# Sixteen-head attention before a coupling net, a state-space block and experts: front in another order on two queues, turns through the score banks, value products in half pieces

## What was changed

- Front: the first layer's modulation weights are loaded first and the second's behind the projection weights; the identity comes between the two halves of x. The query and key parts of the first sequence go to DRAM ahead of the work on the second sequence. The rows of the first two heads' pair are loaded part by part as each part has landed, keys on SyncE's queue and queries on ScalarE's; the other half follows on SyncE's. The first leg takes its heads in the order 0, 2, 1, 3, so that the first eight tiles need only the first half. The first three row-maximum tiles come between the projections of chunks 2 and 3. The spreading of the modulation input goes from VectorE to GpSimd, the fills of the value columns go behind.
- Turns: the turn of the maxima and that of the results take a bank of the three score banks. ScalarE copies both out; VectorE keeps the reciprocal (now from SBUF) and GpSimd divides. The row maxima keep their two pairs for themselves.
- Value products: each group of four matmuls of 512 columns becomes two groups of four of 256 columns, placed apart in four strings, one for each quarter of a leg.

```diff
-        for l in range(2):
-            ac.dma_start(self.cT[l][:], A[f"cT{l}"]).then_inc(*self.in_c[l].up(16))
-            ac.dma_start(self.wmod[l][:], A[f"L{l}_wmod"]).then_inc(*self.in_c[l].up(16))
+        self.ac_load_modulation(0)
         for b in range(NB):
             sp.dma_start(self.X[:, b * TB:(b + 1) * TB, :],
                          A["L0_attn_x"][b].rearrange("(k p) d -> p k d", p=P)).then_inc(*self.in_x[b].up(16))
-        sp.dma_start(self.ident[:], A["k_ident"]).then_inc(*self.in_k.up(16))
+            if b == 0:
+                sp.dma_start(self.ident[:], A["k_ident"]).then_inc(*self.in_k.up(16))
...
+            self.ac_load_modulation(1)
...
+            back = [sb(f"av_tok{s}", [P, CH]) for s in range(2)]
...
+            def load_first(engine, rows, side, part):
+                engine.wait_ge(*to_dram[0][part].at())
+                for i, p in enumerate((Q_ROWS, K_PARTS)[side]):
+                    if p == part:
+                        engine.dma_start(rows[8 * i:8 * i + 8, 0:2], quads[side, 0, :, 0, part].rearrange(
+                            "s d t -> d s t")).then_inc(*first_half.up(16))
...
+            def score_bank():
+                u = len(read)
+                return u % 3, read[u - 3] if u > 2 else (exped.sem, 0)
...
+            def tile_of(leg, k):
+                return ((0, 2, 1, 3)[k // 4], k % 4) if leg == 0 else (k // 8 * 2 + k % 2, k % 8 // 2)
...
+            def pe_max_score(leg, k, half):
+                t = NU * leg + k
+                j, qt = tile_of(leg, k)
+                s, row = head_rows(leg, j)
+                if half == 0:
+                    if t == 0:
+                        pe.wait_ge(*first_half.at())
+                    elif k == (0 if leg else 8):
+                        pe.wait_ge(*loaded_at[leg // 2])
+                    wait_from(pe, max_read.sem, t - 1)
+                mm = pe.matmul(mps[:, t % 2 * 2 + half, :], qp[row:row + KR, s, leg % 2, qt * P:(qt + 1) * P],
+                               kp[row:row + KR, s, half * CH:(half + 1) * CH], start=True, stop=True)
+                if half:
+                    mm.then_inc(*max_mm.up())
...
+            def pe_max_turn(leg, bank, free):
+                pe.wait_ge(split.sem, 4 * leg + 4)
+                wait_from(pe, *free)
+                pe.transpose(eps[:, bank, 0:64].bitcast(BF16)[0:3 * NU, :],
+                             ms[leg % 2][:].rearrange("p h a k -> p (h a k)"), self.identb[:]).then_inc(*max_turned.up())
+            def ac_max_turn(leg, bank):
+                ac.wait_ge(max_turned.sem, leg + 1)
+                wait_from(ac, max_in[leg % 2].sem, 64 * (leg // 2))
+                ac.activation(mt[leg % 2][:], eps[:, bank, 0:64].bitcast(BF16)[0:3 * NU, :], ACT.Copy).then_inc(
+                    *turn_read.up())
...
+            def pe_out(leg, bank, free):
+                pe.wait_ge(av_out.sem, leg + 1)
+                wait_from(pe, *free)
+                for k in range(4):
+                    mm = pe.transpose(eps[:, bank, k * P:(k + 1) * P], ot[leg % 2][:, k * P:(k + 1) * P],
+                                      self.ident[:])
+                mm.then_inc(*out_mm.up())
+            def ac_out(leg, bank):
+                ac.wait_ge(out_mm.sem, leg + 1)
+                wait_from(ac, divided.sem, leg - 1)
+                ac.activation(back[leg % 2][:], eps[:, bank, :], ACT.Copy).then_inc(*res_out.up())
+            def ve_recip(leg):
+                ve.wait_ge(res_out.sem, leg + 1)
+                wait_from(ve, divided.sem, leg - 1)
+                ve.reciprocal(rc[leg % 2][:], back[leg % 2][:].rearrange("p (k j c) -> p k j c", k=4, j=4)[
+                    :, :, :, HD]).then_inc(*recips.up())
+            def po_divide(leg):
+                h, qh = leg // 2 * 4, leg % 2
+                po.wait_ge(recips.sem, leg + 1)
+                po.tensor_tensor(
+                    ox[:, h:h + 4, 4 * qh:4 * qh + 4, :].rearrange("p j k d -> p k j d"),
+                    back[leg % 2][:].rearrange("p (k j c) -> p k j c", k=4, j=4)[:, :, :, 0:HD],
+                    rc[leg % 2][:][:, :, :, None].to_broadcast([P, 4, 4, HD]), ALU.mult).then_inc(*divided.up())
...
+            def max_turn(leg):
+                bank, free = score_bank()
+                pe_max_turn(leg, bank, free)
+                ac_max_turn(leg, bank)
+                sp_max_turn(leg)
+                read.append(turn_read.at())
+            def results(leg):
+                bank, free = score_bank()
+                pe_out(leg, bank, free)
+                ac_out(leg, bank)
+                read.append(res_out.at())
+            def divide(leg):
+                ve_recip(leg)
+                po_divide(leg)
...
+            def score(e):
+                if e < 32 * NLEG:
+                    bank, free = score_bank()
+                    pe_score(e // 32, e % 32, bank, free)
+                    ac_exp(e // 32, e % 32, bank)
+                    read.append(exped.at())
...
+            def pe_av(leg, kt, half):
+                a, quad = 8 * leg + kt, leg // 2
+                qs = slice(half * CH // 2, (half + 1) * CH // 2)
+                if kt == half == 0:
+                    pe.wait_ge(v_put.sem, 4 * quad + 4)
+                    wait_from(pe, av_out.sem, leg)
+                pe.wait_ge(exped.sem, 4 * a + 4)
+                for j in range(4):
+                    mm = pe.matmul(avp[32 * j:32 * j + 32, qs], va[quad % 2][:, j, kt, :], pt[a % 4][:, j, qs],
+                                   start=(kt == half == 0), stop=(kt == TB - 1), skip_group_check=True)
+                if half:
+                    mm.then_inc(*av_mm.up())
...
+            def ahead(v):
+                max_score(2 * v)
+                max_score(2 * v + 1)
+                if v % 2 == 0 and 2 <= v < 18:
+                    rows_in[(v - 2) // 8].append(self.mod_row((v - 2) // 8, (v // 2 - 1) % 4))
+                if v == 17:
+                    self.ve_mod_cols(1, self.pe_mod_cols(1))
+                if v == NU + 2:
+                    for m in ring.out():
+                        pe.wait_ge(*m)
+                    max_turn(0)
+                    for half in range(2):
+                        sp_load(1, half)
...
-                    if c % 2:
-                        sp_parts_out(c // 2)
-                    if c == 1:
-                        sp.wait_ge(*early_rows)
-                        sp.wait_ge(*to_dram[0].at())
-                        sp_load(0, 0)
+                def values(c):
                     bank = ring.take()
                     pe_values(c, bank)
                     v_ready.append(ac_values(c, bank))
                 col = lambda i: lambda b: self.mcol[0][:, i, b:b + 1]
                 self.turn(normed, col(1), col(0), (scaled,), done=ht, by=(0, 0, 0, 1), chunks=(0, 1))
+                pe.wait_ge(*in_w.at())
                 for c in range(2):
                     project(c)
+                for c in range(2):
+                    values(c)
+                sp_parts_out(0)
+                self.ac_silu_c(1)
+                for engine in (sp, ac):
+                    engine.wait_ge(*early_rows)
+                for part in range(3):
+                    load_first(sp, kp, 1, part)
+                    load_first(ac, qp[:].rearrange("d s a q -> d s (a q)"), 0, part)
+                sp_load(0, 1)
+                for l in range(2):
+                    self.po_spread(l)
+                po.wait_ge(*part_lo.at())
+                po_value_columns()
                 ve.wait_ge(*self.ln_aggr.at())
                 normed += [self.ve_ln_apply(self.X, t, root) for t in range(TB, NT)]
                 self.turn(normed, col(1), col(0), (scaled,), done=ht, by=(0, 0, 0, 1), chunks=(2, 3))
+                ahead(0)
+                project(2)
+                ahead(1)
+                ahead(2)
+                project(3)
                 for c in range(2, NC):
-                    project(c)
-                for l in range(2):
-                    self.ve_spread(l)
-                ac.wait_ge(*early_rows)
-                ac.wait_ge(*to_dram[0].at())
-                load_half(ac, 0, 1)
+                    values(c)
+                sp_parts_out(1)
                 po.wait_ge(*part_lo.at())
                 po_ones(2, NS)
...
-            def max_pair():
-                g = len(read)
-                return 2 * (g % 2), read[g - 2] if g > 1 else (max_read.sem, 0)
...
-            def ve_max_turn(leg, bank):
-                ve.wait_ge(max_turned.sem, leg + 1)
-                wait_from(ve, max_in[leg % 2].sem, 64 * (leg // 2))
-                ve.tensor_copy(mt[leg % 2][:], mps[:, bank, 0:64].bitcast(BF16)[0:3 * NU, :]).then_inc(*turn_read.up())
...
-            def ve_divide(leg, bank):
-                h, qh = leg // 2 * 4, leg % 2
-                res = mps[:, bank, :].rearrange("p (k j c) -> p k j c", k=4, j=4)
-                wait_from(ve, divided.sem, leg - 1)
```

(132 more changed lines are left out.)

128 lines of the change are left out of this document (54 added, 74 removed).

## The computation

```python
def _L0_attn_ref(x, Wq, Wk, Wv):          # x: (2, 1024, 128), normed and modulated
    NUM_HEADS = 16
    N, S, D = x.shape
    H = NUM_HEADS
    hd = D // H                            # 8
    q = (x @ Wq.T).reshape(N, S, H, hd).transpose(0, 2, 1, 3)
    k = (x @ Wk.T).reshape(N, S, H, hd).transpose(0, 2, 1, 3)
    v = (x @ Wv.T).reshape(N, S, H, hd).transpose(0, 2, 1, 3)
    energy = jnp.einsum('nhqd,nhkd->nhqk', q, k)
    attn = jax.nn.softmax(energy / jnp.sqrt(jnp.float32(hd)), axis=3)
    out = jnp.einsum('nhql,nhld->nhqd', attn, v)
    return out.transpose(0, 2, 1, 3).reshape(N, S, D)
# then: the coupling net (3 cycles), a two-layer state-space block, and 8 experts with top 2
```

## Baseline

| what | value |
|---|---|
| measured, median of 3 (lowest, highest) | 1277.56 us (1277.19, 1285.29) |
| profiled execution: its own time | 1281.57 us |
| profiled execution: span | 1279.9 us |
| mean granted TensorE clock | 0.917 |
| first row-maximum matmul / last row-maximum reduction begin at | 41.6 us / 404.0 us |
| busy from 20 to 40 us: TensorE, VectorE, ScalarE | 9.75, 12.37, 5.39 us |
| busy from 40 to 80 us: TensorE, VectorE, ScalarE (clock 0.50) | 33.71, 27.96, 6.68 us |
| busy from 230 to 390 us: TensorE, VectorE, ScalarE (clock 0.98) | 140.29, 145.88, 124.02 us |
| VectorE reading a turn of maxima / reciprocal / division, median of 16 each | 0.206 / 0.248 / 0.292 us |

### Profiler output for the unedited kernel

The page is one execution under the profiler, slowest core; times in us unless marked ns, Lnnn a source line. Parts: engine busy times, 40 slices in busy tenths (PEclk is TensorE's granted clock), DMA queues, the critical chain, the costliest instruction groups (busy, mean ns, idle before and its releaser), DMA issues.

```text
span 1279.9 us, 19237 instructions
## 1 busy us (share of the span) xinstructions
PE 1117.8 (87%) x6837; PEld 658.6 (51%) x6837; DVE 1022.0 (80%) x1367; ACT 808.4 (63%) x1588; POOL 520.3 (41%) x419
## 2 busy tenths in 40 slices
PE   6789888887898785799999999999999997669993
PEld 4122111121121222346888887447888886459893
DVE  6679888899896336677999998688999998577775
ACT  3148777787788634378777773588777770535561
POOL 5300330001000001302777877105998776436563
PEclk8569999999899887779999999989999998779997
DMA  5100000000000002010222221011222220911124
GB/s 141 62 25 26 14 26 14 19 21 13 27 1 2 1 0 67 3 51 17 83 83 83 83 90 43 3 52 51 83 83 83 84 83 19 261 18 45 41 49 113
DMA packets 42592, 66.01 MB, mean 52 GB/s; under 512 B 12057, under 2 KB 25497, under 8 KB 42498
## 3 DMA queue, kind: packets, MB, share of 16 engines
q1 hardware_dynamic: 36300, 56.16, 14.2%
q0 software_dynamic: 2496, 5.14, 1.7%
q10 hardware_dynamic: 3702, 3.50, 0.9%
HBM read 55.45 MB, written 9.13 MB: 50 GB/s over the span
## 4 chain that ended last, share of the span: by engine, by line
PE 71%; DVE 18%; ACT 5%; issue 3%; DMA 2%; ACTq 0%; DVEq 0%; SPq 0%; POOL 0%; POOLq 0%
PE m_pair L1758 22%; DVE neg_max L615 10%; PE m_pair L1794 9%; PE max_ps L605 8%; PE av_ps L736 8%; PE gate_up_ps L2282 4%; PE score_k L713 2%; PE down_ps L2308 2%; PE m_pair L1303 2%; PE m_pair L1467 1%; PE m_pair L1685 1%; PE cpl_ps L932 1%; PE m_pair L1316 1%; PE moe_ps L2139 1%; PE m_pair L1368 1%
## 5 line engine op out<-in xcount | busy, mean ns | idle before, releaser
L615 DVE TENSOR_REDUCE neg_max<-max_ps 128x1 f32<-128x1024 f32 x256 | 305.0, 1220 | 44.8 <-PE max_ps L605 42.2
L721 ACT ACTIVATE exp_scores<-score_k 128x512 f32<-128x512 f32 x512 | 268.1, 602 | 86.3 <-PE score_k L713 86.0
L1758 PEld LDWEIGHTS m_pair<-filter_w,delta_x_t 128*128 128x128 f32 x2560 | 295.9, 192 | 31.8 <-issue 31.8
L1758 PE MATMUL m_pair<-filter_w,delta_x_t 128*128 128x112 f32 (+3 forms) x2560 | 296.0, 275 | 1.0 <-DVE m_pair L1768 1.0
L1783 POOL TENSOR_TENSOR normed<-h_t,c_row 128x1024 f32<-128x1024 f32 x64 | 152.5, 2383 | 197.7 <-DVE h_t L1768 196.1
L1737 ACT ACTIVATE decay<-delta,a_log 128x1024 f32<-128x1024 f32 x128 | 145.7, 1141 | 92.0 <-DVE h_t L1768 92.0
L605 PE MATMUL max_ps<-k_rows,q_rows 48*128 48x512 bf16 x512 | 156.9, 414 | 42.4 <-DVE neg_max L615 31.6
L713 PE MATMUL score_k<-q_rows,k_rows 51*128 51x512 bf16 x512 | 164.2, 396 | 5.6 <-ACT exp_scores L721 4.0
L1729 ACT ACTIVATE filter_w<-filter,b_t 128x112 f32<-128x112 f32 (+1 forms) x576 | 167.5, 374 | 0.0
L1768 DVE TENSOR_TENSOR_SCAN h_t<-decay,m_pair 128x1024 f32<-128x1024 f32 x64 | 146.3, 2286 | 21.4 <-PE m_pair L1758 21.4
L1788 POOL TENSOR_TENSOR h_t<-h_t,normed 128x1024 f32<-128x1024 f32 x64 | 151.4, 2365 | 5.3
(11 more groups left out here) (298 smaller groups left out, 1367.3 us busy)
## 6 DMA issues: line engine op xcount, KB each, us to landing
c_row<-c_rows SPq DMA_DIRECT2D x64, 512.0 KB, 3.8
gate_up_all<-in_gate_up_w SPq DMA_DIRECT2D x8, 512.0 KB, 7.8
qk_parts<-part SPq DMA_DIRECT2D x12, 256.0 KB, 3.1
q_rows<-qk_parts SPq DMA_DIRECT2D x90, 32.0 KB
down_all<-in_down_w SPq DMA_DIRECT2D x8, 256.0 KB, 8.2
moe_normed<-normed SPq DMA_DIRECT2D x4, 512.0 KB, 13.2
k_rows<-qk_parts SPq DMA_DIRECT2D x15, 96.0 KB
x<-in_L_attn_x SPq DMA_DIRECT2D x2, 512.0 KB, 6.7
```

What stands on the lines that cost most here:

```text
L615: ve.tensor_reduce(nm[leg % 2][:, 4 * j + qt:4 * j + qt + 1], mps[:, bank:bank + 2, :].rearrange("p a q -> p (a q)"), AX_X, ALU.max, negat ...
L721: ac.activation(pt[a % 4][:, HEADS[r % 4], :], eps[:, e % 3, :], ACT.Exp, scale=SC).then_inc(*exped.up())
L1758: mm = pe.matmul(vps[blk][:, lo:hi], self.duT[b][:, c, blk * P:(blk + 1) * P], wf[g % 3][:, lo:hi], start=True, stop=True)
```

## A guess before measuring

VectorE's row maxima, waiting for TensorE to fill bank pairs, were taken to bound the legs. 17 us from the legs and 4 from the front gave 1277.6 - 17 - 4 = 1256 us, range 1241 to 1273.

## Timing with the edit

Faster: a run takes 2.6% less time than it did.

| | before | after |
|---|---|---|
| measured, median (lowest, highest) | 1280.11 us (1277.19, 1285.29) | 1246.32 us (1245.18, 1247.42) |
| ratio, 95% interval | | 0.9737 [0.9709, 0.9765] |
| span of the profiled execution | 1279.9 us | 1243.9 us |
| first row-maximum matmul | 41.6 us | 29.8 us |
| first splitting of the maxima | 67.5 us | 61.0 us |

The maxima of a leg are split once all 16 are there, so from the first splitting to the last are 15 legs. By these marks the spans differ by 36.0 us: 6.5 up to the first splitting, 30.8 over the 15 legs (337.8 against 307.0 us, 22.52 against 20.47 us a leg), 0.7 from there to the last exponent, then 7.7 up to the scan, -3.1 in the scan, and -6.6 behind it. The code behind the first attention is the same in both kernels.

The account below looks back on a forecast made before the run.

Parts of the forecast that it names:

- What sets the pace: In the legs: VectorE's row maxima set the pace, standing idle 2.0 us a leg until TensorE had filled a pair of banks.
- How long a value group holds the next maximum: In TensorE's order: a value group holds back the next maximum matmul by 1.0 us, half groups by about half of that.
- What two halves cost: In TensorE's leg: two half groups cost 0.1 to 0.3 us more than each of 8 whole ones, 0.8 to 2.4 us.
- the offer: In each leg: up to 2.5 us, from VectorE's waits (2.0), the division (0.29) and the read of turned maxima (0.21).
- The gain of a leg: In the legs: 1.0 to 1.3 us saved a leg, over some 15 legs 17 us.
- the tight order of three engines: In the legs after the change: all three engines stand near 19 us, leaving 1.0 to 1.3 us of gain a leg.
- ScalarE as a brake: In the legs: ScalarE, busy 120.7 us with exponents and idle 36.6 before them, takes 0.8 us more a leg.
- The front: Before the legs: first maxima start some 9 us sooner, but the second sequence's work falls between early maxima; 4 us gained.
- Outside the legs: Behind the legs: the last division grows longer by under 1 us; no other change there is forecast.

## Afterwards

### Why the prediction was right, and where its sum was off

The change made the kernel 33.8 us faster (1280.11 to 1246.32 us). The main cause is that a leg of 16 row maxima takes 20.5 us where it took 22.5, over 15 legs 30.8 of the 36.0 us by which the two profiled spans differ. VectorE's row maxima set the pace, and VectorE had waited for TensorE to fill a pair of PSUM banks: its idle time ahead of the maxima fell from 2.01 to 0.94 us a leg. Putting the whole value groups back lengthened an undisturbed leg (one of the 7 to 9 of 15 that have one length, at a granted clock of 1.00) by 0.90 us, putting both turns back by 0.89, of the 2.03 us that it had gained. The forecast was 1256 us with a range of 1241 to 1273, in this direction and for this reason.

- **What sets the pace (right).** The forecast took the reductions of VectorE as the bound and read 2.0 us of idle time a leg ahead of them. From 100 to 360 us it was 2.01 us a leg before and 0.94 us after, with the same cause named in the rows, the maximum matmuls. VectorE's pace was not the whole of it: from 225 to 262 us the chain that ended last ran through its reductions for 36% of the time before and 58% after, and else mostly through TensorE.
- **How long a value group holds the next maximum (right).** Four value matmuls of 512 columns hold it back by 1.0 us; half a group was taken to hold it by about half, and does so by 0.57 us. With the same half groups always two in succession, 1.0 us at a time, the kernel took 1260.7 us, the same as with whole groups (1261.3 us), and VectorE's idle time was the same 15.5 us in 260. So what counts is how long the maxima are held back at a time, not the size of the matmuls. The Trainium skill says in TensorE: Matmul & The Clock Gate, in the section Part 3: Packing small matmuls — row/col tiling, that small matmuls in different tiles of the array run concurrently. The trace agrees: a group of four f32 matmuls of 32 output rows and 512 columns each is through after 1.0 us, and a single f32 matmul of 128 output rows and 512 columns holds the next one back by 0.86 us (at 30 us in the kernel before, clock 1.00).
- **What two halves cost (right).** The forecast put 0.1 to 0.3 us on each pair of halves. It is 2 x 0.57 - 1.0 = 0.14 us where they stand apart and nothing where they stand together. It took back part of the offer because TensorE would come near VectorE. TensorE did come near, as the chain above shows, but it makes one maximum matmul and one score matmul in 0.22 us side by side, and its longer list went into idle time: it waited for VectorE ahead of the maximum matmuls for 24.9 us in 260 before and 9.5 after.
- **The gain of a leg (the step that was mis-sized).** The forecast saw up to 2.5 us on offer, took 1.2 to 1.5 off for the tight order of three engines and kept 1.0 to 1.3, 17 us in all. It was 2.05 us, 30.8 in all, or 2.18 by the reductions counted from 100 to 360 us. Three things make 2.12 of these: 1.07 us less waiting (so 0.94 of the offer stayed behind, where 1.2 to 1.5 were taken off), 0.50 us of work that left VectorE (0.21 for the maxima's turn and 0.29 for the division, both of which the forecast had), and 0.55 us that it had not: reductions that follow each other without a wait overlap, so that a wait that is gone gives back some 0.09 us more than itself. Four in a row start 1.13 us apart where one alone lasts 1.22, and a leg's 16 took 19.09 us of VectorE's time before and 18.54 after. In the Trainium skill, VectorE: DVE Perf Modes gives in the section The TRN2 errata — SBUF-src ops pay a fixed extra latency per instruction 120 cycles beside one for each element for a read from PSUM at 0.96 GHz, as an estimate 1144 / 0.96 = 1192 ns for 1024 elements. The trace has 1.21 to 1.22 us for one alone and 1.13 in a row, so by that estimate a part of the fixed cost is hidden there.
- **ScalarE as a brake (wrong in size).** It took over 0.86 us a leg (0.26 for the maxima's turn, 0.60 for the results), about as the 0.8 forecast, but had the room. From 100 to 360 us its idle time ahead of the exponents fell from 58.1 to 24.9 us.
- **Pieces and turns.** The forecast did not part them, and each turned out to be worth about as much as the other. In undisturbed legs whole value groups cost 0.90 us when put back alone, both turns (in the maxima's pairs, read by VectorE) 0.89. With the new front and one of the two parts new, such a leg was 1.14 us (pieces) or 1.13 us (turns) shorter than before, and 2.03 with both. Averaged over all 15 legs the parts cost less, 0.5 and 0.7 us, among other things because the kernel after ran two late legs at a granted clock of 0.86 and 0.92 that both of these kernels ran at 1.00.
- **What in the turns matters.** First the banks. With the turns in the maxima's pairs but read by ScalarE, an undisturbed leg took 20.35 us, the same as with VectorE reading them there. With the turns in the score banks but read and divided by VectorE, it took 19.87. All new it took 19.46. So the banks give 0.5 to 0.9 us a leg; moving the reading and dividing off VectorE gives nothing while the turns hold the pairs, and 0.4 once they do not. By the reductions from 100 to 360 us, or by the mean of 15 legs, the banks give 0.4 to 0.8, and the work up to 0.1 in the pairs and 0.2 to 0.3 in the score banks.
- **The front (right in kind).** The first maximum began 11.8 us sooner, forecast were 9. Part of that was given back, as the forecast said: the first splitting came 6.5 us sooner and the first exponent 7.5. The second sequence's projections now come between the early maxima, with TensorE at a granted clock of 0.63 from 40 to 60 us and 0.50 (1.2 GHz) from 60 to 80. With the old front put back alone the kernel was 5.4 us slower by the medians, but the last exponent came only 2.5 us later; the forecast had 4.
- **Outside the legs.** But for under 1 us at the last division, the forecast took the rest of the program as unchanged. From the last exponent to the last division it took 4.4 us after and 3.5 before, as forecast. In the two traces it was 2.0 us longer after, but as a sum of larger parts: 7.7 us shorter from the last exponent to the scan, 3.1 longer in the scan and 6.6 longer behind it.

Left open: the timed differences of the experiments hold much that stands in no leg. With both turns put back, 10.7 of the 28.3 us between the two spans are legs; 9.0 lie between the last splitting and the last exponent and 9.1 from there to the scan. In the three kernels with half groups in which VectorE reads the turns or the turns take the maxima's pairs, the stretch from the last splitting to the last exponent lasted 33 to 34 us at granted clocks of 0.59 to 0.79, and in the kernel after 25.0 us at 1.00. From 340 to 380 us TensorE had been busy for 38 to 39 us in these kernels and in the kernel after alike. What made the clock fall there and not in the kernel after was not settled, so the medians of these kernels overstate what a turn costs, and undisturbed legs are the better measure.

### What to carry to other kernels

Where one engine's in-order list feeds two consumers, ask how long a single block of the one holds back the other, and compare it with the time that the other's double buffer covers: here cutting the block in two and setting the pieces apart was worth 0.9 us in an undisturbed leg of 20, and the two pieces side by side were worth nothing. A rarely used transfer should not borrow a buffer of the pair that sets the pace; let it take one of the ring that has slack. Here taking its work off the pacing engine was worth nothing until that was done. Compare single rounds at full clock and without other work before you believe a difference of medians of some per cent: here a mean over 15 legs, or over 260 us, mixed in legs at a granted clock of 0.86, and a median mixed in several microseconds from other stages.

### What the runs showed of the hardware

- TensorE's granted clock differs between the kernels in stages whose code is the same, and several microseconds go with it. The stretch just ahead of the scan, in the kernel before and then in the kernel after (window, us, then PE, PEld, DVE, ACT, POOL busy with counts, PEclk, DMA share, GB/s):

```profile
515.00:589.00 74.00, 64.97 (x174) 29.24 (x173) 52.32 (x89) 46.99 (x68) 8.93 (x6) 0.77 0.08 23
```

```profile
476.00:543.00 67.00, 57.97 (x175) 27.18 (x174) 52.72 (x91) 46.84 (x68) 9.35 (x6) 0.85 0.08 26
```

The same 174 or 175 matmuls took 7 us longer at a mean clock of 0.77 than at 0.85. With whole value groups put back the stretch had 0.77 and 74 us again.

- The loop over the experts' 39 tiles took 115.1 us before, first to last of its up matmuls, 121.6 after and 125.1 with whole value groups put back, each at a granted clock of 1.00. The waits of ScalarE differ in kind, first before, then after (engine, line, what it waited for: us, times, longest):

```profile
ACT silu_gate L2295 <- DVE gate L2290: 45.4, 39, 1.9
```

```profile
ACT silu_gate L2357 <- DVE gate L2352: 22.4, 18, 2.4
ACT silu_gate L2357 <- issue: 20.7, 16, 1.5
ACT tile_out L2378 <- remote: 6.0, 7, 1.3
```

Waits of over 1 us without a releaser that the profile knows ("issue" and "remote", up to 1.5 us in the kernel after) appear there and in all six kernels built from it, and not before. At `silu_gate` they replace waits for VectorE: the sum is 43.1 us after and 45.4 before. The 6.0 us ahead of `tile_out` are new and nearly as much as the 6.5 us by which the loop grew. What they are was not tested.
